# Attention softmax sums with GpSimd adding probability tiles first, three probability buffers and a compact reciprocal

## The diff under test

GpSimd adds the probabilities of key tiles 0 and 1, and of 2 and 3, and the ones-matmul runs once on each sum, in slots 1 and 3 of a group, not in every slot. `prob` gets three buffers, for key tiles 0, 1, 2, 1; PV of a slot runs in the next slot. The sums leave `ps_s` one slot after the values leave `ps_v`; a transfer gathers one row of each head into 128x64, VectorE inverts that, and two more transfers spread it over 128x512. The stacks become a ring of three places, and the batch loop is unrolled by three. The sign product goes from GpSimd to VectorE, and routing handles two row tiles per instruction. Units and M steps move to other slots.

```diff
-    [("V3", 0)],
+    [("V2", 0)],
+    [("Q2", 0)],
+    [("K2", 0)],
+    [("MT1", 0), ("V3", 0)],
     [("OUT0", -1)],
...
-MAX_STEPS = [[(1, s) for s in range(3, 6)], [(1, s) for s in range(6, 11)], [(1, s) for s in range(11, 16)],
-             [(2, s) for s in range(0, 3)]]
+MAX_STEPS = [[(1, s) for s in range(0, 5)], [(1, s) for s in range(5, 11)], [(1, s) for s in range(11, 16)], []]
+PROB_OF = [0, 1, 2, 1]
...
-        steps = [("S", 0), maxima[0], ("S", 1)] + rest[:2] + [("S", 2)] + rest[2:2 + few] + [("S", 3)] + rest[2 + few:]
-        slots.append((steps, [("PV",), ("SUM",)]))
+        sums = [("SUM",)] if t % KT in (1, 3) else []
+        slots.append([("S", 0)] + first + [("S", 1), ("PV",)] + rest[:2] + [("S", 2)] + sums + rest[2:2 + few] + [("S", 3)] + rest[2 + few:])
...
-        q_stack = sb("q_stack", [P, G, HG, T], F32R)
+        q_stack = sb("q_stack", [P, 3, HG, T], F32R)
-        prob = sb("prob", [P, HG, T])
+        prob = sb("prob", [P, 3, HG, T])
...
 # queue of the transfers
             def to_stack(...):
+                wait(sp, score_mm, 16 * (group - 2))
...
+            def norm_gather(n, g):       # at S 0 of a group's slot 2
+                sp.wait_ge(sum_ready, G * n + g + 1)
+                sp.dma_start(rc[:, 0, :], recip[0:P:DH, :].rearrange("i (m c) -> i m c", c=16)).then_inc(rc_in, 16)
+
+            def norm_spill(n, g):        # at S 3 of slot 2
+                sp.wait_ge(rc_ready, G * n + g + 1)
+                sp.dma_start(norm_rows.rearrange("i (m c) -> (i m) c", c=16), rc[:, 1, :]).then_inc(rc_out, 16)
+
+            def norm_spread(n, g):       # at the last unit part of slot 2
+                sp.wait_ge(rc_out, 16 * (G * n + g + 1))
+                sp.dma_start(recip[:, :],
+                             norm_rows.unsqueeze(1).to_broadcast([HG, DH, T])).then_inc(recip_in, 16)
...
 # TensorE
+            def sums(n, g, pair):
+
+                if pair == 0:
+                    wait(pe, sum_ready, G * n + g)
+                for i in range(HG):
+                    pe.wait_ge(pre_add, 8 * (G * n + g) + 4 * pair + i + 1)
+                    last = mm(ps_s[DH * i:DH * (i + 1), :], ones[:, 0:DH], prob[:, 2 * pair, i, :],
+                              start=(pair == 0), stop=(pair == 1))
+                last.then_inc(sum_mm, 1)
...
 # ScalarE, ahead of an exponential
+            def free_prob(b, t, i):
+
+                kt = t % KT
+                if kt == 0 and i == 0:
+                    wait(act, sum_mm, 2 * (4 * b + t // KT) - 1)
+                elif kt == 2 and i == 0:
+                    wait(act, sum_mm, 2 * (4 * b + t // KT))
+                elif kt in (1, 3):
+                    if i == 0:
+                        wait(act, pv_mm, 16 * b + t - 1)
+                    wait(act, pre_add, 4 * (2 * (4 * b + t // KT) + (-1 if kt == 1 else 0)) + i + 1)
...
 # VectorE
-                                vec.reciprocal(recip[:, cols], recip[:, cols]).then_inc(recip_ready, 1)
+                        if kt == 2 and step[0] == "M" and maxima == 3 and present(an):
+                            dve.wait_ge(rc_in, 16 * (G * an + ag + 1))
+                            vec.reciprocal(rc[:, 1, :], rc[:, 0, :]).then_inc(rc_ready, 1)
+                        elif kt == 3 and step == ("S", 3) and present(an):
...
+                            dve.wait_ge(recip_in, 16 * (G * an + ag + 1))
+                            dve.wait_ge(raw_ready, G * an + ag + 1)
+                            vec.tensor_tensor(attn_t[:, at, :], attn_t[:, at, :], recip[:, :], ALU.mult).then_inc(attn_ready, 1)
...
 # GpSimd
-                gp.tensor_tensor(s, s, slope_sign[:, :], ALU.mult).then_inc(signed_ready, 1)
+            def presum(n, g, pair):      # pair 0 in slot 2 of the group, pair 1 in slot 0 of the next
+
+                first = 16 * n + 4 * g + 2 * pair
+                pool.wait_ge(pv_mm, first + 1)
+                for i in range(HG):
+                    pool.wait_ge(prob_ready, 4 * (first + 1) + i + 1)
+                    total = prob[:, 2 * pair, i, :]
+                    gp.tensor_tensor(total, total, prob[:, 1, i, :], ALU.add).then_inc(pre_add, 1)
```

More of the change, by code:

```diff
@@ L128, in order_of_slots @@
                 outs.setdefault(at, []).append(("E", unit[0], unit[1]))
-        ordered.append([s for k in range(len(steps) + 1) for s in outs.get(k, []) + steps[k:k + 1]] + end)
+        ordered.append([s for k in range(len(steps) + 1) for s in outs.get(k, []) + steps[k:k + 1]])
     return ordered
@@ L141, with ring, attn_ring @@
 LN2_STEPS = 19
-CHOOSE_STEPS = 9
-ROUTE_STEPS = 17
+ONEHOT_STEP = 8
+CHOOSE_STEPS = 10
+ROUTE_STEPS = 22
 def run_batches(eng, batch):
     for b in range(-2, 2):
-        batch(b)
-    with eng.Fori(2, B - 2) as b:
-        batch(b)
+        batch(b, b % 3)
+    with eng.Fori(2, B - 4, 3) as b:
+        for ahead in range(3):
+            batch(b + ahead, (2 + ahead) % 3)
     for b in range(B - 2, B + 1):
-        batch(b)
+        batch(b, b % 3)
+def ring(phase, offset, g):
+    return (phase + offset + g) % 3
+def attn_ring(phase, offset, g):
+    return (G * (phase + offset) + g) % 6
 def preparing(b, t, slot):
@@ L497, in batch @@
                         elif name[0] in "QK":
-                            to_stack(n, int(name[1]), "QK".index(name[0]))
+                            to_stack(n, int(name[1]), "QK".index(name[0]), ring(phase, offset, int(name[1])))
                         elif name[:2] == "MT":
[L500 to L505, removed]
+                            shift_rows(n, int(name[2]), ring(phase, offset, int(name[2])))
+                    for r in range(R):
+                        if NORM_SLOT[r] == t and present(b - 1):
+                            n = b - 1
+                            sp.wait_ge(base_ready, n * R + r + 1)
+                            apart(sp, sync_carrier)
+                            sp.dma_start(out_rows[n, r], back_h[:, r, :]).then_inc(base_out, 16)
                     first = isinstance(b, int) and b == -2
@@ L617, in batch @@
                             wait(pe, prob_ready, 64 * b + 4 * t + i - 1)
-                            mm(ps_t[:, i % 2, :], k_stack[0:SHIFT_ROWS, g, i, kt * P:(kt + 1) * P],
-                               q_stack[0:SHIFT_ROWS, g, i, :], start=True, stop=True).then_inc(score_mm, 1)
+                            mm(ps_t[:, i % 2, :], k_stack[0:SHIFT_ROWS, at, i, kt * P:(kt + 1) * P],
+                               q_stack[0:SHIFT_ROWS, at, i, :], start=True, stop=True).then_inc(score_mm, 1)
                         elif step[0] == "U" and present(b + step[2]):
[L621 to L637, removed]
@@ new lines, in stages @@
+                for r in range(R):
+                    if present(n) and SIGN_SLOT[r] == t:
+                        act.wait_ge(xf_ready, R * n + r + 1)
+                        wait(act, route_vec, ROUTE_STEPS * (2 * n + r // 2 - 1) + 2)
+                        a(sign[:, r % 2, :], xf[:, r % 2, :], ACT.Sign).then_inc(sign_ready, 1)
+            def free_prob(b, t, i):
[8 more added lines that the diff above has]
+                    wait(act, pre_add, 4 * (2 * (4 * b + t // KT) + (-1 if kt == 1 else 0)) + i + 1)
@@ L805, in batch @@
+            def batch(b, phase):
                 for t in range(SLOTS):
@@ L927, in ln1_last, with route @@
                 last.then_inc(ln1_stats, 1)
[L929 to L931 removed]
+            def route(n, pair):
+                first = ROUTE_STEPS * (2 * n + pair)
                 done = [0]
@@ new lines, in pick @@
+                for r in range(2):
+                    oh, off = onehot[:, r, :], off_mask[:, r, :]
+                    yield step(vec.scalar_tensor_tensor(cand, oh, tok_ext[:, 0, r:r + 1], off, ALU.mult, ALU.add))
+                    yield step(vec.tensor_tensor(tile_max[:, :], tile_max[:, :], cand, ALU.max))
+                    yield step(vec.scalar_tensor_tensor(cand, oh, tok_ext[:, 1, r:r + 1], off, ALU.mult, ALU.subtract))
+                    yield step(vec.tensor_tensor(tile_min[:, :], tile_min[:, :], cand, ALU.min))
@@ L983, in pick @@
                 assert done[0] + CHOOSE_STEPS == ROUTE_STEPS
             def routing(b, t):
-                for slot, stage in ((PICK_SLOT, pick), (ROUTE_SLOT, route)):
-                    if t in slot and present(b - 1):
-                        for count in stage(b - 1, slot.index(t)):
+                for slot, off, pair, stage in ((ROUTE_SLOT[0], 1, 0, route), (PICK_SLOT[0], 1, 0, pick),
+                                               (ROUTE_SLOT[1], 1, 1, route), (PICK_SLOT[1], 2, 1, pick)):
+                    if t == slot and present(b - off):
+                        for count in stage(b - off, pair):
@@ L1053, in _ @@
             run_batches(dve, batch)
+            for count in pick(B - 1, 1):
+                dve.wait_ge(route_vec, count)
             chain_end = [0]
```

384 lines of the change are left out of this document (206 added, 178 removed).

## The computation

```python
h = tokens(x)                         # embedding, convolution, soft positions: (16, 512, 512)
z = layernorm(h)
q, k, v = (z @ W.T + b for W, b in ...)           # 16 heads of 32
scores = einsum('bhqd,bhkd->bhqk', q, k) / 32 ** 0.5
weights = softmax(scores, axis=-1)
attn = einsum('bhqk,bhkd->bhqd', weights, v)
h = h + attn @ Wout.T + bout
xf = layernorm(layernorm(h)) * gamma + beta        # the second one inside the feed-forward part
# routing: sign(xf) against 8 cluster and 64 tile signatures, argmax, 8 dims per token,
# a spline on those dims with limits taken over all tokens of a tile
h = h + spline_out
```

## Baseline

| | |
|---|---|
| median of 3 runs | 2361.22 us (2360.94 to 2363.4) |
| span of the profiled execution | 2354.5 us |
| TensorE matmul busy | 2085.5 us, 89% |
| VectorE busy | 1700.7 us, 72% |
| ScalarE busy | 1104.9 us, 47% |
| GpSimd busy | 761.7 us, 32% |

### Profiler output for the unedited kernel

One profiled execution on the slowest core, in us unless ns is written; L12 is line 12 of the kernel. 1 busy time (PEld: TensorE's weight loads), 2 busy tenths in 40 slices (PEclk: granted clock), 3 DMA queues, 4 the chain that ended last, 5 costly groups with the idle time before them and its releaser, 6 DMA issues.

```text
span 2354.5 us, 37111 instructions
## 1 busy us (share of the span) xinstructions
PE 2085.5 (89%) x10028; PEld 1172.8 (50%) x10028; DVE 1700.7 (72%) x3401; ACT 1104.9 (47%) x2100; POOL 761.7 (32%) x1188
## 2 busy tenths in 40 slices
PE   4899999999999999999999999999999999983770
PEld 1555554555555455555555554555554555531560
DVE  4475787878787877878787878778787878774670
ACT  3254554546464545555454645455554545351100
POOL 1010424142332424242423323242423232234377
PEclk7899999999999999999999999999999999997655
DMA  3423241414132322314141423223241414120022
GB/s 126 99 66 84 62 106 42 122 33 100 45 96 67 90 77 72 95 47 114 37 102 39 99 62 94 73 72 95 51 111 46 101 35 102 38 61 14 6 2 2
DMA packets 105913, 164.06 MB, mean 70 GB/s; under 512 B 37777, under 2 KB 40721, under 8 KB 101649
## 3 DMA queue, kind: packets, MB, share of 16 engines
q1 hardware_dynamic: 94480, 157.99, 26.4%
q0 software_dynamic: 11264, 4.46, 1.9%
HBM read 26.82 MB, written 33.82 MB: 26 GB/s over the span
## 4 chain that ended last, share of the span: by engine, by line
PE 58%; DVE 13%; issue 10%; ACT 7%; SPq 6%; POOL 3%; DMA 2%; DVEq 0%; ACTq 0%; POOLq 0%
PE ps_u L538 12%; PE ps_u L589 9%; PE ps_t L618 8%; PE ps_v L631 8%; PE ps_s L635 6%; PE ps_m L610 6%; DVE recip L1029 4%; DVE row_max L1022 3%; POOL out_h L1257 3%; SPq L467 3%; SPq L464 2%; PE ps_u L570 2%; DMA k_stack<-k_stack 2%; ACT prob L814 2%; PE ps_u L574 1%
## 5 line engine op out<-in xcount | busy, mean ns | idle before, releaser
L814 ACT ACTIVATE prob<-ps_t 128x512 f32<-128x512 f32 x1024 | 583.5, 599 | 766.1 <-PE ps_t L618 764.7
L1022 DVE TENSOR_REDUCE row_max<-ps_m 128x1 f32<-128x512 f32 x1024 | 684.8, 680 | 198.9 <-PE ps_m L610 188.6
L610 PE MATMUL ps_m<-k_stack,q_stack 96*128 96x512 f32 x1024 | 449.6, 439 | 63.4 <-DVE row_max L1022 54.4
L618 PE MATMUL ps_t<-q_stack,k_stack 98*128 98x512 f32 x1024 | 483.5, 473 | 2.2 <-ACT prob L814 2.0
L618 PEld LDWEIGHTS ps_t<-q_stack,k_stack 98*128 98x128 f32 x1024 | 192.6, 189 | 283.7 <-issue 231.3
L1029 DVE RECIPROCAL recip<-recip 128x128 f32<-128x128 f32 x256 | 239.0, 940 | 73.2 <-ACT attn_t L776 62.1
L631 PE MATMUL ps_v<-prob,v 128*32 128x512 f32 x2048 | 284.1, 616 | 0.7 <-ACT attn_t L776 0.7
L610 PEld LDWEIGHTS ps_m<-k_stack,q_stack 96*128 96x128 f32 x1024 | 194.0, 189 | 172.3 <-DVE row_max L1022 114.6
L1226 POOL TENSOR_TENSOR xf<-xf,onehot 128x512 f32<-128x512 f32 x64 | 69.1, 1080 | 636.2 <-DVE tile_idx L957 636.2
L635 PE MATMUL ps_s<-prob,ones 128*32 128x512 f32 x2048 | 273.5, 595 | 0.0
L589 PE MATMUL ps_u<-wo,attn_t 128*128 128x512 f32 x512 | 253.5, 600 | 16.5 <-DVE attn_t L1033 15.6
(11 more groups left out here) (193 smaller groups left out, 3410.5 us busy)
## 6 DMA issues: line engine op xcount, KB each, us to landing
q_stack<-qk_hi SPq DMA_DIRECT2D x256, 64.0 KB, 2.0
q_stack<-qk_lo SPq DMA_DIRECT2D x256, 64.0 KB, 2.0
q_stack<-q_stack SPq DMA_DIRECT2D x64, 256.0 KB, 3.3
k_stack<-qk_hi SPq DMA_DIRECT2D x256, 64.0 KB, 2.0
k_stack<-qk_lo SPq DMA_DIRECT2D x256, 64.0 KB, 2.0
k_stack<-k_stack SPq DMA_DIRECT2D x64, 256.0 KB, 3.3
back_h<-out_h SPq DMA_DIRECT2D x64, 256.0 KB, 3.5
out_h<-back_h SPq DMA_DIRECT2D x64, 256.0 KB, 3.1
```

What stands on the lines that cost most here:

```text
L610: mm(ps_m[:, s % 2, :], q_stack[0:SCORE_ROWS, mg, i, qt * P:(qt + 1) * P], k_stack[0:SCORE_ROWS, mg, i, :], start=True, stop=True).then_in ...
L618: mm(ps_t[:, i % 2, :], k_stack[0:SHIFT_ROWS, g, i, kt * P:(kt + 1) * P], q_stack[0:SHIFT_ROWS, g, i, :], start=True, stop=True).then_inc( ...
L814: a(prob[:, i, :], ps_t[:, i % 2, :], ACT.Exp, scale=float(DH) ** -0.5).then_inc(prob_ready, 1)
L1022: vec.reduce_max(row_max[:, mg % 2, k:k + 1], ps_m[:, k % 2, :], X_AXIS).then_inc(max_ready, 1)
```

## Forecast, written ahead of the run

The prediction took TensorE as the bound: 2361 us, less 133 us of removed ones-matmuls, plus 8 us of net new waits, gives 2236 us, with a range of 2185 to 2305 us.

## On the chip

Slower: a run takes 28.9% more time than it did.

The changed kernel takes 3043.49 us (median of 4, 3036.36 to 3050.02) against 2361.08 us: a ratio of 1.289 (95% interval 1.2865 to 1.2923). It is 682 us slower.

A forecast was written before the change was run, and what follows sets the result against it.

The forecast's parts named there:

- What bounds the kernel: TensorE bounds the kernel where the change acts: matmuls busy 123 to 124 us of a 131 us batch, 7 to 8 us gaps.
- Removed ones-matmuls, 133 us: On TensorE, half of the ones-matmuls go: 8.3 us less a batch, 133 us over 16, coming off almost in full.
- GpSimd has room: GpSimd's 32 additions a batch add 41 us to 41.5, less the moved sign products, fitting a batch of about 122 us.
- About one slot before their ones-matmul: Most GpSimd additions have about one slot, 7.6 us, before the ones-matmul that reads their sum.
- 1.2 us of new waits a batch: Charge for the reciprocal's transfer chain on the stacks' queue, VectorE's in-order wait, the ring of three and GpSimd's longer blocks.
- 0.7 us of old gaps given back: Credit per batch for TensorE's old gaps; set against the new waits it leaves 8 us net over 16 batches.
- tail risk, of 4 us a group: Late gather stalls 64 groups about 2 us, work behind as much again: 256 us, giving 2384 us; slower by over 0.2%: 0.10.
- some 2 us each: Each of the compact reciprocal's three transfers per group, on the queue that also feeds the stacks, takes some 2 us.
- The reciprocal: On VectorE, 16 reciprocals a batch, 15.0 us, become four over half as many elements, some 2 us by scaling.

## Looking back

### Why the prediction was wrong

The forecast was 2236 us; the kernel takes 3043 us. The main cause is waits of TensorE that the change made: its idle time rose from 6.5 to 40.6 us a batch, and with the gaps the granted clock fell from 1.00 to 0.87, so that its busy time rose from 122.2 to 133.3 us although it had fewer matmuls. Together that is 45 us a batch, or 725 us if all 16 batches were like those in the middle; 682 us were measured. Nearly all of the idle time stands in four places: in front of scores that wait for the shift rows (two rows made from a group's row maxima and sent into `q_stack` by transfer), 12.2 us a batch; in front of the transposes of VectorE's shift, 10.4 us; in front of projections and products that wait for VectorE's `qk_lo` and `z_t_lo`, copied out of the accumulators, 12.2 us; and in front of row maxima, 4.8 us.

- **What bounds the kernel: right, and read too simply.** TensorE was at 95% and its work set the time. The prediction took the bound as given and changed one term of it. But the change also moved the work that feeds TensorE: in the kernel before, the keys of a group were projected two to six slots ahead of the first row maximum that reads them, in the changed kernel two to three.
- **Removed ones-matmuls, 133 us: right as work, wrong as time.** Their busy time over two batches fell from 33.3 to 20.1 us. As time it never showed. In three timetables a kernel with GpSimd's additions and half the ones-matmuls ran against one with ones-matmuls on every key tile and no additions, and the first was slower by 36, 50 and 175 us. (The pairs differ in two more things: without additions the sums are copied out a slot earlier, and ScalarE's exponentials do not wait for GpSimd.)
- **"GpSimd has room": the load was right, the price was missed.** 41 us a batch were forecast, and 40.6 us measured (649.6 us over 16 batches, 1295 ns each). But the same number of additions in the kernel before, into a tile that nobody reads, cost 95 us by themselves. VectorE's small instructions that read SBUF took longer beside them: `tile_min`, which reads two tiles, rose from 223 to 660 ns on average, and `off_mask`, which reads one, from 335 to 689. In the changed kernel single `tile_min` instructions lie between 207 and 1206 ns, nearly the length of one addition. The reductions did not stretch: `row_max` took 679 ns with and without the idle additions, and `key_max`, which reads SBUF, 220 ns. In the pairs above, TensorE waited 71, 125 and 168 us in 1400 us for VectorE's row maxima and shift with the additions, and 15, 41 and 85 us without. "About one slot before their ones-matmul" also left out a reader: the exponentials of key tiles 1 and 3 overwrite the buffer that the additions read, and waited for them 24.5 us in 1400 us in the changed kernel and 83.9 us in the pair with 175 us between its kernels. The Trainium skill (SBUF — State Buffer, "Who interferes with whom") says that a VectorE instruction with two SBUF inputs contends with a GpSimd instruction that reads SBUF, and that on trn2 a tensor_reduce never does; the traces agree with both.
- **The step that failed: 1.2 us of new waits a batch.** Against 0.7 us of old gaps given back, the prediction let TensorE's idle time grow by 0.5 us a batch; it grew by 34 us. The prediction named the place (one in-order queue, VectorE waiting in order for the first of three transfers) and priced more than that only as a tail risk, of 4 us a group. Two parts of the step were wrong. It took the three transfers of the compact reciprocal at some 2 us each and VectorE's wait for the first alone. In 32 groups the gather took 2.3 to 3.1 us until the reciprocal began, the spread 4.8 to 6.1 us until the multiplication began, and the whole chain 8.8 to 15.3 us, since a key copy stands between its transfers in many groups; VectorE waits in order for the gather and for the spread (117.7 and 160.1 us in 1400 us). And it did not follow the order within the queue: the key copy of nine issues, 6.7 us in the traced group, stood ahead of the shift rows, which there left 7 us after the shift was ready (3.7 us on average).
- **What the runs gave back.** With the compact reciprocal undone alone the kernel took 2755 us, 288 us less. With its three transfers issued by ScalarE, the gather right behind the copy of the sums, it took 2919 us, 125 us less: VectorE's wait for the gather was gone, the wait for the shift rows was not. With the units alone moved, queries and keys one slot earlier, it took 2828 us, 215 us less, and TensorE's wait for the shift rows fell from 98.0 to 11.0 us in 1400 us. With the norm, sign and routing of the batch before alone spaced out it took 2955 us, 88 us less: ScalarE had waited in order for GpSimd's affine step of the layer norm (5.2 us at one place) with a projection's copy behind it, and TensorE's wait for `qk_lo` fell from 53.2 to 13.2 us in 1400 us. These overlap, and a cured wait can come back elsewhere: with the shift rows alone issued by ScalarE their wait fell from 98.0 to 7.3 us, that in front of row maxima rose from 39.5 to 107.5, and the time stayed (3041 us).
- **The reciprocal: a wrong size, and harmless.** The prediction (and the section on the change) took the gathered tile for half of the sums; the trace has 128x16 elements, 253 ns each time. VectorE's 239 us became 16 us, a little more relief than forecast. But VectorE stood idle 227 us in front of it, for the gather, and 327.5 us in front of the multiplication, for the spread.
- **The clock: not in the sum.** The removed work should have left 122.2 - 8.3 = 113.9 us of busy time a batch; 133.3 were measured. 113.9 us at a clock of 0.87 in place of 1.00 would be 131 us, an estimate from these rows, so the clock explains nearly all of the difference. Matmuls behind a gap of 4.9 us took 1.94 us for eight, at a granted clock of 0.50, against 1.07 us ahead of it, at 1.00. So each microsecond of waiting cost more than itself. The Trainium skill (TensorE: Matmul & The Clock Gate, "What's actually happening") says that the throttled clock is the default and that activity releases it; the fall to 0.87 with the gaps agrees.
- **What stays open.** With the reciprocal in place, the shift rows issued by ScalarE, ones-matmuls on every tile, queries and keys projected a slot earlier, and norm, sign and routing spaced out, the kernel still takes 2553 us, and 2532 us with the reciprocals a slot earlier. Stacks of three places alone, in the kernel before, cost 41 us. The remaining 130 us, if these effects simply add, were not traced to a part. Candidates that were not run alone are the rest of the new timetable (paired routing, the values matmul one slot later, reductions in three slots of four) and the sign product on VectorE. Spreading the reductions again over four slots cost 112 us (2644 against 2532 us): TensorE then waited 77.4 us in 1400 us for key copies. Four places beside three probability buffers were not tried.

### What to carry to other kernels

Where one engine is at 95%, the gaps that are not there are held away by the timetable: before pricing a change by the work that it removes, write down for each in-order queue what stands ahead of what, and how long before its reader each item now leaves. A chain of small transfers costs by what stands ahead of it, what stands behind it and who waits in order for it, more than by its bytes. Issued by another engine, the same chain was 122 us faster than the reciprocal in place in one timetable (2606 against 2728 us) and 163 us slower in another (2919 against 2755 us). A shorter wait is not yet a shorter time: look where the next one ends. Work moved to GpSimd is not free because GpSimd is idle; count VectorE's instructions on SBUF that run beside it, above all short ones on the critical path, and every reader and writer of the buffer that it works on.

### What the runs showed of the hardware

GpSimd additions of 1.3 us held up independent VectorE instructions of 0.2 us by up to about a whole addition (0.21 to 1.33 us), and cost 4.1% of the time with no data dependence at all. An issue of a stack copy took about 0.6 us on the queue (0.33 to 0.81 us for the transfers of the compact reciprocal), so a copy of nine issues occupied it for 5.7 us in the kernel before and 6.7 us in the traced group, although each transfer landed in 2.0 to 3.3 us. Behind the gap of 4.9 us TensorE ran at the lower of its two clock levels: the granted clock was 0.50 from 1137.4 to 1141 us, 0.77 in the next 4 us, and 1.00 after that.
